# An experts' bias carried by the last input, weights split a stage earlier, and two reorderings

**Profile.** One profiled execution on the slowest core, in us unless ns is written; L12 is line 12 of the kernel. 1 busy time (PEld: TensorE's weight loads), 2 busy tenths in 40 slices (PEclk: granted clock), 3 DMA queues, 4 the chain that ended last, 5 costly groups with the idle time before them and its releaser, 6 DMA issues. The chain is left out here.

```text
span 4298.8 us, 69845 instructions
## 1 busy us (share of the span) xinstructions
PE 3999.5 (93%) x23000; PEld 3152.2 (73%) x23000; DVE 3214.3 (75%) x7655; ACT 2290.9 (53%) x5416; POOL 609.3 (14%) x1145
## 2 busy tenths in 40 slices
PE   8997997999889999999999999999999579999788
PEld 6876775777668787787878878788788356666566
DVE  7996776676657777777777777777777589999457
ACT  4445664555556556565565656656556134444344
POOL 2342111101130000000000000000033423333211
PEclk9998998999989999999999999999999679999899
DMA  3001000000000000000000000000000200000001
GB/s 103 0 0 40 0 0 1 0 0 0 18 4 1 2 4 2 5 1 3 4 2 5 1 4 3 2 5 1 4 1 11 68 1 1 0 0 0 28 15 40
DMA packets 35051, 40.77 MB, mean 9 GB/s; under 512 B 6618, under 2 KB 31262, under 8 KB 34722
## 3 DMA queue, kind: packets, MB, share of 16 engines
q1 hardware_dynamic: 33988, 37.16, 3.0%
q10 hardware_dynamic: 800, 0.33, 0.0%
HBM read 33.02 MB, written 4.19 MB: 9 GB/s over the span
## 5 line engine op out<-in xcount | busy, mean ns | idle before, releaser
L1787 ACT ACTIVATE global_prob_t_high<-psum 128x512 fp32r<-128x512 f32 x960 | 569.3, 600 | 559.2 <-PE psum L1898 559.2
L1696 DVE TENSOR_TENSOR global_prob_t_low<-psum,global_prob_t_high 128x512 fp32r<-128x512 f32 x960 | 656.8, 690 | 247.6 <-ACT global_prob_t_high L1787 239.1
L1702 DVE TENSOR_REDUCE global_top<-psum 128x1 f32<-128x480 f32 x1024 | 665.8, 657 | 115.5 <-PE psum L1858 110.2
L1856 PE MATMUL psum<-global_prob_t_high,global_v_low 128*128 128x512 f32 x960 | 455.8, 475 | 1.0
L1856 PE MATMUL psum<-global_k_high,global_q_low 128*128 128x480 f32 x1024 | 391.5, 382 | 14.0 <-ACT spare L1808 11.9
L1858 PE MATMUL psum<-global_k_high,global_q_high 128*128 128x480 f32 x1024 | 392.2, 383 | 0.0
L1857 PE MATMUL psum<-global_k_low,global_q_high 128*128 128x480 f32 x1024 | 389.2, 380 | 0.0
L1857 PE MATMUL psum<-global_prob_t_low,global_v_high 128*128 128x512 f32 x960 | 379.3, 395 | 0.0
L1858 PE MATMUL psum<-global_prob_t_high,global_v_high 128*128 128x512 f32 x960 | 378.8, 395 | 0.0
L1808 ACT ACTIVATE spare<-psum,global_bias 128x480 f32<-128x480 f32 x512 | 336.9, 662 | 18.3 <-DVE global_bias L1705 16.8
L1808 ACT ACTIVATE global_prob<-psum,global_bias 128x480 f32<-128x480 f32 x512 | 336.9, 661 | 1.3
(11 more groups left out here) (476 smaller groups left out, 8317.1 us busy)
## 6 DMA issues: line engine op xcount, KB each, us to landing
x_res<-in_x SPq DMA_DIRECT2D x8, 512.0 KB, 13.1
moe_we<-in_expert_t SPq DMA_DIRECT2D x8, 512.0 KB, 7.5
out<-x_res SPq DMA_DIRECT2D x16, 256.0 KB, 2.2
cho_wqkv<-in_L_ffn_Wqkv SPq DMA_DIRECT2D x2, 1536.0 KB
sel_w<-in_L_xattn_W SPq DMA_DIRECT2D x2, 1024.0 KB, 10.2
self_ctx_t<-in_ctx_t SPq DMA_DIRECT2D x1, 1440.0 KB, 12.6
global_ctx_t<-in_ctx_t SPq DMA_DIRECT2D x1, 1440.0 KB
sel_ctx_t<-in_ctx_t SPq DMA_DIRECT2D x1, 1440.0 KB
```

The lines of the kernel that those rows point to most:

```text
L1696: dve.tensor_tensor(dst, psum, high.bitcast(F32), ALU.subtract).then_inc(ready.sem, 1)
L1702: ins = dve.tensor_reduce(top[:, c:c + 1], w.psum[:, c, 0:chunk], AX.X, ALU.max)
L1787: act.activation(dst, psum, ACT.Copy).then_inc(ready.sem, 1)
L1856: pe.matmul(to, lhs_low, rhs_high, start=start, stop=False)
```

**Old kernel.**

| stretch of the span, us | length | TensorE busy | VectorE busy | ScalarE busy | GpSimd busy | granted clock |
|---|---|---|---|---|---|---|
| 345 to 660, narrow heads | 315 | 292.68 | 222.41 | 196.77 | 52.08 | 0.98 |
| 660 to 686, head of the experts' stage | 26 | 2.34 | 18.00 | 7.95 | 11.36 | 0.51 |
| 686 to 1157, experts' loop | 471 | 448.60 | 326.17 | 238.54 | 47.28 | 0.99 |
| 800 to 1100, inside that loop | 300 | 285.71 | 209.52 | 152.73 | 29.45 | 1.00 |
| 3345 to 3430, ternary stage | 85 | 51.04 | 51.67 | 15.23 | 41.37 | 0.59 |

**Reference program.**

```python
x = x + _L0_xattn_ref(_layernorm(x), ctx_768, ...)
x = x + _L0_ffn_ref(_layernorm(x), ...)            # int8
x = x + _L1_xattn_ref(_layernorm(x), ctx_768, ...)  # 16 heads of 16: "the narrow heads", names self_
x = x + _L1_ffn_ref(_layernorm(x), gate_w, expert_w, expert_b)   # names moe_
x = x + _L2_xattn_ref(_layernorm(x), ctx_768, ...)  # global_
x = x + _L2_ffn_ref(_layernorm(x), ternary_weight, bias, act_scale)  # ternary_
x = x + _L3_xattn_ref(...)
x = x + _L3_ffn_ref(...)

def _layernorm(x, axis=-1, eps=1e-05):
    m = jnp.mean(x, axis=axis, keepdims=True)
    v = jnp.var(x, axis=axis, keepdims=True)
    return (x - m) / jnp.sqrt(v + eps)

def _L1_ffn_ref(tokens, gate_w, expert_w, expert_b):   # 16 experts, 256 -> 256
    logits = jnp.einsum('bsh,eh->bse', tokens, gate_w)
    weights = jax.nn.softmax(logits, axis=-1)
    top2_w, top2_idx = jax.lax.top_k(weights, 2)
    ...
    y = jax.nn.relu(jnp.einsum('nh,edh->ned', flat, expert_w) + expert_b[None, :, :])
    sel = jnp.take_along_axis(y, flat_idx[:, :, None], axis=1)
    out = jnp.sum(sel * flat_w[:, :, None], axis=1)

def _L2_ffn_ref(x, ternary_weight, bias, act_scale):
    scale = jnp.maximum(act_scale, 1e-05)
    x_dq = jnp.clip(jnp.round(x / scale), -127, 127) * scale
    return jnp.einsum('bsi,oi->bso', x_dq, ternary_weight - 1.0) + bias
```

**Patch.** The expert weights become differences: the last feature's row is subtracted from all other rows, the last feature of the normalised tile is the constant 1, and the last row of the weights holds the bias. The gate's weights are treated in the same way with a last row of zeros. The subtraction and the split into high and low parts move into the narrow heads' turns, one expert in every two turns, on GpSimd, ScalarE and GpSimd. The last row of each expert is broadcast from memory to all partitions by one DMA per expert. In the experts' loop, tile u + 2 is measured behind pair 5 and normalised behind pair 6 of tile u. The narrow heads' tables are made between their first turns instead of ahead of them. In the ternary stage GpSimd's sum stands ahead of the roots. A run of 62 empty VectorE instructions in the first stage is dropped.

```diff
-    FETCH_FILL = 62
+    FETCH_FILL = 0
...
             for t in range(-4, 0):
                 turn(t, t % LANES, t // LANES, some(t))
+                if t + 4 < len(between):
+                    between[t + 4]()
...
+                    if s == 0 and exists(0):
+                        take_last_row(pool, w, batch)
+                    if s == 1 and exists(0):
+                        low_of_expert(pool, w, batch)
...
-                turns(dve, turn)
+                turns(dve, turn, make_tables, sum_biases)
...
+                    if s == 1 and exists(0):
+                        high_of_expert(act, w, batch)
...
+    for c in range(CUTS):
+        part = slice(c * EC, (c + 1) * EC)
+        sp.wait_ge(cut_loaded[c].sem, 16 * DK)
+        sp.dma_start(we[P - 1:P, 1, part, :], w.io["L1_ffn_expert_b"][part, :].rearrange("(a e) n -> a e n", a=1)
+                     ).then_inc(cut_loaded[c].sem, 16)
+    row_loaded, row_taken = w.counter("last_row_loaded"), w.counter("last_row_taken")
+    for e in range(EXPERTS):
+        if e > 0:
+            sp.wait_ge(row_taken.sem, row_taken.count(e - 1))
+        sp.dma_start(last_row[:, :], rows[LAST, e, :].partition_broadcast(P)).then_inc(row_loaded.sem, 16)
...
+def take_last_row(pool, w, e):
+    pool.wait_ge(row_loaded.sem, 16 * e + 16)
+    pool.tensor_tensor(we[:, 0, e, :], we[:, 0, e, :], last_row[:, :], ALU.subtract)
+    pool.tensor_tensor(we[0:P - 1, 1, e, :], we[0:P - 1, 1, e, :], last_row[0:P - 1, :],
+                       ALU.subtract).then_inc(row_taken.sem, 1)
+def high_of_expert(act, w, e):
+    act.wait_ge(row_taken.sem, row_taken.count(e))
+    act.activation(we_high[:, :, e, :], we[:, :, e, :], ACT.Copy).then_inc(w.counter("we_high_ready").sem, 1)
+def low_of_expert(pool, w, e):
+    pool.wait_ge(high_ready.sem, high_ready.count(e))
+    pool.tensor_tensor(we_low[:, :, e, :], we[:, :, e, :], we_high[:, :, e, :].bitcast(F32), ALU.subtract
+                       ).then_inc(w.counter("we_low_ready").sem, 1)
...
-    STATS_AT, NORM_AT, TURN_AT, GATE_AT, SHIFT_AT, EXP_AT, PICK_AT = 0, 0, 2, 3, 3, 4, 4
+    STATS_AT, NORM_AT, TURN_AT, GATE_AT, SHIFT_AT, EXP_AT, PICK_AT = 5, 6, 2, 3, 3, 4, 4
...
-            dve.tensor_scalar(is_low[:, :], w.ident[0:2, 1:2], -1.0, None, ALU.mult)
-            dve.tensor_copy(ones_r[:, :], w.ones[:, :])
-            chain.link(dve.tensor_copy(be_high[:, :, :], be[:, :, :]))
...
-            layernorm_apply(dve, w, xn[:, 0, :], 0, 0).then_inc(xn_ready.sem, 1)
+            dve.memset(xn[:, :, LAST:D], 1.0)
+            normalise(0, 0)
+            layernorm_stats(dve, w, chain, 1, 1)
             shift(0, 0)
-            for c in range(CUTS):
-                dve.wait_ge(high_ready.sem, high_ready.count(c))
...
+            normalise(1, 1)
             pick_two(0, 0)
...
-            for c in range(CUTS):
-                act.wait_ge(cut_loaded[c].sem, 16 * DK)
-                part = (slice(None), slice(None), slice(c * EC, (c + 1) * EC), slice(None))
-                act.activation(we_high[part], we[part], ACT.Copy).then_inc(high_ready.sem, 1)
...
-                        pe.matmul(bank, ones_r[:, :], be_parts[:, 2 * p:2 * p + 2, :], start=True, stop=False)
                         for k in range(DK):
                             pair = (slice(None), k, slice(2 * p, 2 * p + 2), slice(None))
-                            pe.matmul(bank, xn_low[:, s, k, :], we_high[pair], start=False, stop=False)
+                            pe.matmul(bank, xn_low[:, s, k, :], we_high[pair], start=(k == 0), stop=False)
...
             for t in range(FIRST, B):
+                if 0 <= t + 1 < B:
+                    if t + 1 >= 2:
+                        pool.wait_ge(x_updated.sem, x_updated.count(t - 1))
+                    pool.tensor_tensor(x_bias[:, (t + 1) % 2, :, :], tiles(t + 1),
+                                       bias.unsqueeze(1).to_broadcast([P, LANES, D]),
+                                       ALU.add).then_inc(x_biased.sem, 1)
                 if t + 3 < B:
...
-                if 0 <= t + 1 < B:
...
```

More of the change, by code:

```diff
@@ L909, in stage, with turns @@
         attn_cols, share_cols = w.psum[:, 7, 0:inner], w.psum[:, 7, inner:2 * inner]
-        def turns(eng, turn):
+        def turns(eng, turn, *between):
             def some(t):
@@ L952, in turn, with nothing, weights_of_experts @@
                                            ALU.add).then_inc(x_biased.sem, 1)
-                turns(pool, turn)
+                    if s == 0 and exists(0):
+                        take_last_row(pool, w, batch)
+                    if s == 1 and exists(0):
+                        low_of_expert(pool, w, batch)
+                def nothing():
+                    pass
+                def weights_of_experts():
+                    gate, gate_last, _ = w.held["gate"]
+                    pool.wait_ge(w.counter("gate_loaded").sem, 16 * 3)
+                    pool.tensor_tensor(gate[:, :, :], gate[:, :, :],
+                                       gate_last[:, :].unsqueeze(1).to_broadcast([P, DK, EXPERTS]), ALU.subtract)
+                    for c in range(CUTS):
+                        pool.wait_ge(w.counter(f"cut{c}_loaded").sem, 16 * 3)
+                turns(pool, turn, nothing, nothing, nothing, weights_of_experts)
                 chain.restart_always()
@@ L960, in _ @@
                 dve.wait_ge(loaded.sem, all_loaded)
[L962 to L973, removed]
@@ L974, in _, with make_tables @@
-                dve.wait_ge(bias_psum.sem, bias_psum.count(0))
-                chain.link(dve.tensor_tensor(bo[:, :], share_cols, bo[:, :], ALU.add))
-                dve.engine_nop().then_inc(bias_ready.sem, 1)
+                def make_tables():
+                    dve.memset(top[:, :, :], 0.0)
+                    dve.tensor_copy(bv_wide[:, :, :], bv[:, :].unsqueeze(2).to_broadcast([P, parts, P]))
+                    dve.tensor_reduce(mask[:, :], w.ident[:, :].rearrange("p (r a e) -> p a r e", a=pair, e=dim),
+                                      AX.XY, ALU.max)
+                    chain.link(dve.tensor_reduce(is_col[:, :], w.ident[:, :].rearrange("p (r k) -> p k r", k=rows)
+                                                 [:, 0:cols, :], AX.X, ALU.max))
+                    dve.tensor_tensor(bk_masked[:, :, :], bk[:, :].unsqueeze(2).to_broadcast([P, parts, pair]),
+                                      mask[:, :].unsqueeze(1).to_broadcast([P, parts, pair]), ALU.mult)
+                    chain.link(dve.tensor_scalar(less_col[:, :, :],
+                                                 is_col[:, :].unsqueeze(2).to_broadcast([P, cols, NCTX]), -1.0, None,
+                                                 ALU.mult))
+                    dve.engine_nop().then_inc(tables_ready.sem, 1)
@@ L978, in turn, with sum_biases @@
+                def sum_biases():
+                    dve.wait_ge(bias_psum.sem, bias_psum.count(0))
+                    chain.link(dve.tensor_tensor(bo[:, :], share_cols, bo[:, :], ALU.add))
+                    dve.engine_nop().then_inc(bias_ready.sem, 1)
                 def turn(t, s, batch, exists):
@@ L1068, in _, with bias_of_values, nothing @@
                 pe.wait_ge(loaded.sem, all_loaded)
[L1069 to L1072, removed]
+                def bias_of_values():
+                    pe.wait_ge(tables_ready.sem, tables_ready.count(0))
+                    for k in range(parts):
+                        last = pe.matmul(share_cols, bv_wide[:, k, :], wo[:, k, :], start=(k == 0), stop=(k == parts - 1))
+                    last.then_inc(bias_psum.sem, 1)
+                def nothing():
+                    pass
                 def turn(t, s, batch, exists):
@@ L1166, in turn @@
                         last.then_inc(share_psum.sem, 1)
-                turns(pe, turn)
+                turns(pe, turn, nothing, bias_of_values)
         w.advance(**{name: B for name in ("ctx_copied", "k_psum", "k_ready", "v_psum", "v_ready")})
@@ L1191, in place_experts, with place_expert_parts, sb @@
     w.held["experts"] = ctx.enter_context(nc.sbuf_tensor("moe_we", [P, DK, EXPERTS, D], F32))
-def issue_experts(sp, w):
-    we = w.held["experts"]
+def place_expert_parts(nc, w, ctx):
+    def sb(name, shape, dt=F32):
+        return ctx.enter_context(nc.sbuf_tensor(f"moe_{name}", shape, dt))
+    w.held["expert_parts"] = (sb("we_high", [P, DK, EXPERTS, D], F32R), sb("we_low", [P, DK, EXPERTS, D], F32R))
+    w.held["last_row"] = sb("last_row", [P, D])
+    w.held["gate"] = (sb("gate", [P, DK, EXPERTS]), sb("gate_last", [P, EXPERTS]), sb("iota", [P, EXPERTS]))
@@ new lines @@
+LAST = D - 1
+def issue_experts(sp, w):
+    we, last_row, (gate, gate_last, iota) = w.held["experts"], w.held["last_row"], w.held["gate"]
+    rows = w.io["expert_t"]
+    gate_loaded = w.counter("gate_loaded")
+    sp.dma_start(gate[:, :, :], w.io["gate_t"].rearrange("(k p) e -> p k e", p=P)).then_inc(gate_loaded.sem, 16)
```

(99 more changed lines are left out.)

**Effect.** Change in run time: -2.5%.

The changed kernel takes 4197.86 us (median of 4, 4196.49 to 4201.38) against 4304.4 us before (median of 4): a ratio of 0.9752, 95% interval 0.9735 to 0.9769. Its span in the profile is 4194.7 us, 104.1 us less than before. The loop of the experts gave 73.3 us of that, the head of their stage 21.0, the ternary stage 13.5.

What follows compares the result with a forecast made beforehand. The prediction took TensorE to set the pace in the experts' loop. Loop 75, head 22, ternary order 10 and tables 3, less 8 for new narrow-head instructions, gave 102 us less: 4201 us, range 4172 to 4236.

Steps and rivals of the forecast that it cites:

- 75 were forecast: Experts' loop: 75 us less, from 60 for the bias matmuls and 22 for TensorE's wait, with 7 taken back.
- the forecast 60 us: Experts' loop: 256 bias matmuls removed, each costing TensorE 0.234 us, together worth 60 us.
- forecast at 22 us: Experts' loop: measuring two tiles ahead removes TensorE's wait for the normalised tile, 22 us in 32 tiles.
- The 7 us that were taken back for VectorE and the logits: Experts' loop: VectorE comes close at some 11.6 us per tile, logits may wait for ScalarE's copy; 7 us given back.
- forecast to lose 20 us up to the first matmul: Experts' head: with biases and weights ready, an estimated 6 us of work is left, so 20 us go.
- The 2 us forecast for a higher clock: Experts' head: TensorE idles less and starts at a higher clock, 2 us less.
- 3 us gained from later tables: Narrow heads: tables made between turns give 3 us.
- 8 lost to the new instructions: Narrow heads: new GpSimd and ScalarE instructions cost 8 us through later queries and VectorE slowed beside GpSimd.
- The ternary order was forecast at 10 us: Ternary stage: the sum ahead of roots removes a 16.5 us wait of VectorE, of which 10 us were expected.
- The dropped empty instructions were left at zero: First stage: dropping the empty VectorE instructions was counted as 0 us.
- The strongest way to the other side: Narrow heads: GpSimd delays roots over 6.5 us in each of 16 batches, about 4315 us; chance of slower 0.02.

**Why the prediction was right.**

The prediction was 4201 us, 102 us less than before; 4197.86 us were measured, and in the spans 104.1 us less. The main cause was named: TensorE bounds the experts' loop, one matmul in seven goes, and its one regular wait goes too. The loop fell from 468.3 to 395.0 us, by 73.3 us, where 75 were forecast. That the two agree within 2 us is in part luck: two terms of that sum were mis-sized, one effect was not foreseen, and the errors cancelled. The starts of TensorE's matmuls in the traces give the loop as about 60 + 28 + 9 - 24 = 73 us:

- The 256 bias matmuls are worth the forecast 60 us of TensorE's time (0.234 us each). Taken alone they don't give it: with tiles measured one ahead, leaving them out of the kernel before shortened the loop by only 29.7 us, since the wait for the normalised tile grew by 27.6 us. That tile comes nearly a fixed time after the tile's first matmul (5.85 us before, 5.98 us without the bias matmuls), however short the matmuls between are.
- Measuring two tiles ahead was forecast at 22 us (the wait in the trace, 0.70 us per tile). Put into the kernel before by itself it shortened the loop by 28.1 us. The forecast took the idle time in the row for the price of the stop. Matmuls start 0.234 us apart but are recorded as 0.395 us long, so the row leaves out the 0.16 us by which a stop breaks that overlap, 5 us in 32 tiles. The Trainium skill, "Trainium Kernel Development and Optimization", section "Performance Expectations", says that matmul busy time is a bad metric for how close a kernel is to roofline, because matmuls are pipelined; this trace shows them overlap, with 0.395 against 0.234 us.
- The 7 us that were taken back for VectorE and the logits became 24 us. The mechanism was the forecast one: VectorE comes close. It is late with its last add before each second tile, ScalarE waits 43.8 us in all for that add (15.3 us in the kernel before), and behind ScalarE TensorE waits for a free bank and for the copy ahead of the logits. The waits recorded for TensorE are 7.1 and 6.0 us; measured from start to start, the transpositions and logits take 23.6 us longer than in the kernel before with tiles measured two ahead, again more than the rows say. A ring of four slots, which divides the 16 pairs, was not tried.
- Not foreseen: the matmuls that stay start closer together, 0.228 us on average after 0.234, which is 9 us for 1536 of them. It is no effect of either part. The kernel before with either part alone keeps 0.234; the changed kernel with one tile ahead, with the roots first or with the split back at the head keeps 0.227 to 0.228. Its cause is open.

With tiles measured two ahead, the loop takes 440.2 us with the bias matmuls (in the kernel before) and 395.0 us in the changed kernel: 45.2 us, which is the 60 and the 9 less the 24. The parts alone, 29.7 and 28.1 us, add up to 57.8, and 73.3 were measured together. Of the 15.5 us between, 9 are the closer starts; the rest is that less comes back as waiting. Taking two ahead out of the changed kernel lengthened the loop by 41.0 us, since TensorE then waits 58 us for the normalised tile and no longer for ScalarE.

The head of the experts' stage was forecast to lose 20 us up to the first matmul, and went from 26.1 to 5.1. With the split of the weights alone put back at the head it was 15.1 us: 10.0 of the 21 come from the split. The other 11 were not tried by themselves, but the traces place them: tile 0 was normalised 13.1 us after the last update of x and now is after 2.3 us, and before it stood the loading, rounding and subtracting of the bias. The 2 us forecast for a higher clock are not in the head: from the first matmul to the first add are 4.4 us in both kernels. Matmuls start 0.43 us apart, at the clock's lower level (0.50 granted in the first 5 us of the kernel before), for 5.7 us before and for 2.7 us now, which is worth 1.4 us, inside the loop.

The narrow heads were forecast at 3 us gained from later tables and 8 lost to the new instructions. They became 3.5 us longer. Without the split, and with the row subtractions left in, they took 312.2 us, 4.2 less than before, so that the split costs 7.7 us there. The later tables were not tried by themselves; 4.2 us is what they and the row subtractions come to together, in a piece that differs by up to 2 us between kernels with the same work in it. Moving the split was therefore a wash: the changed kernel with the split back at the head takes 4198.44 us, the changed one 4197.86.

The ternary order was forecast at 10 us. With the roots put first again the kernel took 4212.4 us, 14.5 more, and the stage 88.3 us instead of 74.8. VectorE's wait of 16.5 us for the sum went whole; its wait for TensorE there rose from 13.5 to 17.2 us.

The dropped empty instructions were left at zero. Against the kernel before that is about right (the rest of the span moved by 1.9 us), but they are not idle ballast: in the kernel before with tiles measured two ahead, keeping them took 4296.1 us and dropping them 4273.25.

The strongest way to the other side, GpSimd's new work delaying the roots by over 6.5 us per batch, did not come: the narrow heads' whole loss to the split was 7.7 us, and 6.7 us of it was TensorE waiting for queries behind ScalarE's new instruction. VectorE's waits for the roots did not grow.

**What to carry to other kernels.**

Before pricing a removed instruction at its pace, look for a wait that is anchored to something else in the same period: here half of 60 us turned into waiting until the anchored chain was moved a tile earlier. Price a stop of TensorE from start to start of its matmuls, and not by the idle time in a row: here 22 us of recorded wait cost 28, and 13 us cost 24. Taking work off a head pays only what its new place does not charge; one 0.62 us instruction ahead of a result that TensorE waits for cost nearly what ten microseconds of head were worth. And time a part of a change by its own stage as well as by the whole kernel: a shift of the program of one engine hid 22 us of a 28 us gain three stages later.

**What the runs showed of the hardware.**

- Where VectorE's later code lies matters by some 20 us. With the loop's tail unrolled and the 62 empty instructions kept, or with neither, the span behind the ternary stage was 16 to 22 us longer, with four waits of VectorE of up to 3.4 us that are put down to nothing on the core ("remote", 13.0 us). With exactly one of the two lengths in place they are absent. These four waits hold 13.0 of the 16 to 22 us. That these are fetches of instructions is the likely reading, not one that a row names. The Trainium skill, "Runtime: NRT & Kernel Launch", section "Instruction fetch mechanics", says that an engine holds two blocks of instructions and that a taken branch to a target outside them has to wait for a fetch; the dependence on 62 instructions of length agrees with that, and no run here shows the blocks themselves.
- The pace of the same 128x512 matmuls at a granted clock of 1.00 isn't one number: 0.234 us apart on average in the kernel before and in its variants with either part alone, 0.227 to 0.228 us apart (1.36 us for six) in the changed kernel and in its variants with one tile ahead, with the roots first and with the split back at the head. So neither the missing bias matmul by itself nor the place of the measuring or of the split makes the difference. What does was not tried and stays open; at 1536 matmuls it is worth 9 us.
- VectorE's wait can reach TensorE through ScalarE. In every second tile of the changed kernel ScalarE waits for VectorE's last add, for up to 2.9 us, and TensorE then stops twice inside the loop, for up to 0.5 us until a bank is free and up to 0.4 us until the copy ahead of the logits is made.
